# One engine instead of two for copying a head pair's output out of PSUM

**Profile.** The page is one execution under the profiler, slowest core; times in us unless marked ns, Lnnn a source line. Parts: engine busy times, 40 slices in busy tenths (PEclk is TensorE's granted clock), DMA queues, the critical chain, the costliest instruction groups (busy, mean ns, idle before and its releaser), DMA issues.

```text
span 863.8 us, 15425 instructions
## 1 busy us (share of the span) xinstructions
PE 760.2 (88%) x4432; PEld 662.0 (77%) x4433; DVE 553.7 (64%) x1542; ACT 455.5 (53%) x701; POOL 375.3 (43%) x427
## 2 busy tenths in 40 slices
PE   4598989998999899899899989898688898999982
PEld 3497988887788688788779868776467687888872
DVE  4775885865693784678478478768955644444463
ACT  3476736753873764586377368466434343444430
POOL 5413541365356246435625633523872532333453
PEclk9799999999999999999999999999899999999997
DMA  7001101110211111111121101333711323222564
GB/s 244 2 1 55 46 10 54 32 39 28 69 28 45 54 37 54 45 37 27 36 63 37 45 19 38 103 117 91 252 54 44 98 69 110 72 67 68 165 202 162
DMA packets 47144, 60.86 MB, mean 70 GB/s; under 512 B 10266, under 2 KB 35794, under 8 KB 47104
## 3 DMA queue, kind: packets, MB, share of 16 engines
q1 hardware_dynamic: 34736, 39.69, 16.2%
q0 software_dynamic: 4896, 12.35, 4.0%
q10 hardware_dynamic: 7472, 8.32, 3.0%
HBM read 43.35 MB, written 17.87 MB: 71 GB/s over the span
## 4 chain that ended last, share of the span: by engine, by line
PE 29%; issue 21%; DVE 15%; POOL 13%; DMA 9%; ACT 8%; SPq 4%; POOLq 0%; DVEq 0%; ACTq 0%
PE ps L1577 9%; POOL ot L694 4%; POOL expert_rows L683 3%; DMA recip<-sum_reciprocals 3%; DMA sum_reciprocals<-rsums 3%; PE ps L1675 2%; PE ps L1663 2%; PE ps L1850 2%; DVE qs L1245 2%; PE ps L1852 2%; PE ps L1851 2%; DVE prob L1174 2%; PE ps L1648 2%; PE ps L1649 2%; PE ps L1836 2%
## 5 line engine op out<-in xcount | busy, mean ns | idle before, releaser
L694 POOL TENSOR_TENSOR ot<-ring,recip 64x376 f32<-64x376 f32 x128 | 135.0, 1055 | 248.3 <-DMA recip<-sum_reciprocals 242.0
L889 ACT ACTIVATE prob<-ps 128x1488 f32<-128x1488 f32 x64 | 90.3, 1411 | 138.1 <-PE ps L1649 137.9
L1663 PE MATMUL ps<-prob,vo 128*128 128x376 f32 x256 | 107.4, 501 | 22.2 <-DVE ring L1159 21.7
L1648 PE MATMUL ps<-qs,kh 128*128 128x376 f32 (+2 forms) x384 | 109.6, 310 | 5.1 <-ACT prob L889 5.1
L1649 PE MATMUL ps<-qs,kl 128*128 128x376 f32 (+2 forms) x384 | 100.2, 297 | 0.0
L896 ACT ACTIVATE prob<-prob 128x1488 f32<-128x1488 f32 x64 | 92.6, 1447 | 1.7
L1850 PE MATMUL ps<-ew,fhh 128*128 x216 | 66.6, 309 | 13.9 <-DVE fhl L1503 11.1
L1648 PEld LDWEIGHTS ps<-qs,kh 128*128 128x128 f32 x384 | 73.6, 192 | 5.9 <-DVE qs L1245 2.9
L1577 PE MATMUL ps<-ew,fxh 128*128 x216 | 74.2, 426 | 3.1 <-issue 2.2
L1664 PE MATMUL ps<-prob,vo 128*128 128x248 f32 x256 | 75.5, 377 | 0.0
L1664 PEld LDWEIGHTS ps<-prob,vo 128*128 128x128 f32 x256 | 49.2, 192 | 32.8 <-issue 1.1
(11 more groups left out here) (245 smaller groups left out, 1922.3 us busy)
## 6 DMA issues: line engine op xcount, KB each, us to landing
recip<-sum_reciprocals SPq DMA_DIRECT2D x124, 94.0 KB, 2.7
xt_rows<-expert_rows SPq DMA_DIRECT2D x54, 129.0 KB, 2.1
x_sb<-x SPq DMA_DIRECT2D x7, 512.0 KB
ew<-w_in ACTq DMA_DIRECT2D x4, 512.0 KB, 4.0
ew<-w_out ACTq DMA_DIRECT2D x4, 512.0 KB, 5.0
ew<-w_in SPq DMA_DIRECT2D x4, 512.0 KB, 5.0
ew<-w_out SPq DMA_DIRECT2D x4, 512.0 KB, 6.2
sums<-ring SPq DMA_DIRECT2D x124, 1.5 KB
```

What stands on the lines that cost most here:

```text
L694: last = g.tensor_tensor(ot[rows, p, :], ring[rows, slot, half, :], recip[rows, slot, :], ALU.mult)
L889: s.activation(buf.rearrange("p (r c) -> p r c", r=3), ps[:, S_BANK:S_BANK + 3, 0:REG], ACT.Tanh, scale=SCALE / SOFTCAP).then_inc(capped, 1)
L1648: t_.matmul(dst, kh[:, g, cols], qs[:, half, j, kt * P:QW], start=True, stop=False)
L1663: t_.matmul(dst[:, 0:QW], vo[:, 0, g, :], r[:, 0:W0], start=True, stop=False)
```

**Timings so far.**

- median of 3 runs: 863.79 us (860.12 to 867.51)
- profiled execution, its own time: 865.58 us
- its span in the trace: 863.8 us
- PE busy: 760.2 us (88%)
- PEld busy: 662.0 us (77%)
- DVE busy: 553.7 us (64%)
- ACT busy: 455.5 us (53%)
- POOL busy: 375.3 us (43%)
- chain that ended last: PE 29%, issue 21%, DVE 15%, POOL 13%, DMA 9%, ACT 8%
- mean granted TensorE clock: 0.968

**Computes.**

```python
h = _L0_tok_ref(x, ...)                       # conv of stride 2, mean of the two frames, layer norm
h = h + _L0_attn_ref(_layernorm(h), Wq, Wk, Wv, Wo)
h = h + _L0_ffn_ref(_layernorm(h), wg1, bg1, wg2, w_in, w_out)   # top 2 of 8 experts
# attention, 16 query heads on 4 key heads, 8 batches of 375 tokens:
scores = jnp.einsum('bqhd,bkhd->bhqk', q, k) * SCALE
scores = SOFTCAP * jnp.tanh(scores / SOFTCAP)
mask = (j <= i) & (j > i - WINDOW)
p = jax.nn.softmax(jnp.where(mask, scores, NEG), axis=-1)
o = jnp.einsum('bhqk,bkhd->bqhd', p, v)
return o @ Wo.T
```

**Change tried.**

`raise_a` copies both banks in one operation of 2 x 376 = 752 columns, when both halves are multiplied. `raise_b` goes, with its calls. The two semaphores become one, so TensorE waits once, before the first half, and SyncE once.

```diff
-        raised = [sem(f"raised{i}") for i in range(2)]
+        raised = sem("raised")
...
             def spread_sums(n, slot):
 
-                sp.wait_ge(raised[0], n + 1)
+                sp.wait_ge(raised, n + 1)
                 sp.dma_start(sums[0:SR, slot, :], ring[64:65, slot, 0, :]).then_inc(sums_in[slot], 16)
-                sp.wait_ge(raised[1], n + 1)
                 sp.dma_start(sums[SR:2 * SR, slot, :], ring[0:1, slot, 1, :]).then_inc(sums_in[slot], 16)
...
             def raise_a(n, p):
 
-                act.wait_ge(pv_done, 2 * n + 1)
+                act.wait_ge(pv_done, 2 * n + 2)
                 if not isinstance(n, int) or n >= NR:
                     act.wait_ge(normed, n - (NR - 1))
-                s.activation(ring[:, p % NR, 0, :], ps[:, O_BANK, 0:QW], F).then_inc(raised[0], 1)
+                s.activation(ring[:, p % NR, :, :], ps[:, O_BANK:O_BANK + 2, 0:QW], F).then_inc(raised, 1)
...
-            def raise_b(n, p):
-
-                dve.wait_ge(pv_done, 2 * n + 2)
-                if not isinstance(n, int) or n >= NR:
-                    dve.wait_ge(normed, n - (NR - 1))
-                v.tensor_copy(ring[:, p % NR, 1, :], ps[:, O_BANK + 1, 0:QW]).then_inc(raised[1], 1)
-
...
                         before = (b - 1) * PAIRS
-                        if j in LATE_PAIRS:
-                            pair = LATE_PAIRS[j]
-                            raise_b(before + pair, pair)
                         if j == 2:
                             invert(before + PAIRS - 3, PAIRS - 3)
...
                     mask(n, p)
-                    if p >= LAG:
-                        raise_b(n - LAG, p - LAG)
...
                 slot_ = p % NR
-                dve.wait_ge(raised[0], n + 1)
-                dve.wait_ge(raised[1], n + 1)
+                dve.wait_ge(raised, n + 1)
...
                 pe.wait_ge(masked, n + 1)
                 buf = prob[:, p % NP_, :]
+                if not isinstance(n, int) or n >= 1:
+                    pe.wait_ge(raised, n)
                 for half in range(2):
                     g = 2 * (p // 4) + half
-                    if not isinstance(n, int) or n >= 1:
-                        pe.wait_ge(raised[half], n)
                     dst = ps[:, O_BANK + half, :]
```

More of the change, by code:

```diff
@@ L1453, in _ @@
             last_pair = BATCHES * PAIRS - 1
-            raise_b(last_pair - 1, PAIRS - 2)
             slots(Turn(BATCHES - 1))
@@ L1467, in _ @@
             invert_in_place(last_pair - 1, PAIRS - 2)
-            raise_b(last_pair, PAIRS - 1)
             invert_in_place(last_pair, PAIRS - 1)
```

**Estimate beforehand.** TensorE was taken to set the pace where the change acts, VectorE in the query stage. Gains of 2, 4 and some 0.6 us less 4 us lost made about 3 us won: 861 us, between 852 and 868.

**After the run.** Faster: a run takes 1.5% less time than it did.

The changed kernel took 850.08 us (median of 4 runs, 848.09 to 854.39) against 862.78 us for the kernel before (4 runs, 860.12 to 867.51). The ratio is 0.9853 with a 95% interval of 0.9822 to 0.9885: 1.5% faster, 12.7 us. The profiled execution took 850.96 us, with a span of 848.7 us.

A forecast was written before the change was run, and what follows sets the result against it.

The forecast's parts named there:

- the wait passes on at the fourth pair: TensorE's wait of about 2.2 us goes, but its transposes await VectorE behind GpSimd's rstd: 0.3 us a batch kept, 2 us.
- Most of the 21.7 us is one wait a batch: TensorE's 21.7 us waiting for VectorE's copy is mostly one wait of about 2.2 us a batch, at the fourth pair.
- The loss in the later pairs: TensorE's first half, right after ScalarE's longer copy, starts 0.32 us later twice a batch: 4 us lost.
- Query stage: VectorE is slowest there; the second of its two copies stands in its way for 0.55 us: 4 us won in 7 batches.
- ScalarE's price: ScalarE's copy of 752 columns takes about 0.79 us, 0.32 us more than its copy before the change.
- The bad case of 877 us: ScalarE's copy waits for both halves, delaying tanh and query splits: 20 us less 7 won; slower by over 1%, chance 0.14.
- the 7 won: Forecast gains: 2 us at the fourth pair, 4 us in the query stage, some 0.6 us in the last batch.
- The end: In the last batch VectorE's copy between two reciprocals goes: some 0.6 us won.

**Why the prediction was wrong.**

The forecast was 861 us, 3 us won, in a range of 852 to 868; the kernel took 850.08 us, 12.7 us less than before. Below, a stretch of the attention is told by ScalarE's tanh, of which there is one for each of the 8 pairs of a batch.

The main cause of the gain: TensorE (and, behind it, ScalarE) no longer waits for a copy that VectorE did late, behind a mask that nobody yet needed. It is shown by a kernel in which VectorE still does all its copies, with six of the eight in a batch only put ahead of the mask: it took 853.26 us against 865.95 us, ratio 0.9846 where the change has 0.9853, and TensorE's wait for the copy fell from 21.7 to 4.1 us. In part it won at other places than the change.

- **What held: the wait passes on at the fourth pair.** The forecast said that of the 2.2 us a batch there only some 0.3 us would be kept, because the transposes need a result of VectorE that waits for GpSimd (`rstd`, the factor of the layer norm). After the change TensorE waits there five times about 2.0 us for that result, 10.4 us in all where it was 11.2, and the stretch took 7.0 us instead of 7.2 where the clock was the same. The forecast counted 7 batches; there are five such waits. With the copy moved forward in that pair alone the kernel took 860.76 us against 864.49 us, 0.5% less.
- **The step that failed: all of the wait was treated as that one wait.** "Most of the 21.7 us is one wait a batch" was carried on into the sum as if it were all. It is five waits, 2.37 + 2.13 + 2.26 + 2.20 + 2.20 = 11.2 us. The other 10.5 us, ten waits of 0.2 to 1.9 us in the first batch and late in the others, entered the sum as nothing. From the eighth tanh of a batch to the first of the next, batches 2 to 7 had 4.5 us of them and became 4.9 us shorter; in the first batch, with 3.1 us of them, 1.8 us net were won. With the copy moved forward in all pairs but the fourth the kernel won 1.2%, 854.89 us against 864.49 us.
- **A path that the forecast did not have: the router's exponential.** VectorE made the exponential's input (`shifted`) right behind its copy, and ScalarE held the next tanh until then. From the sixth tanh to the seventh about 0.46 us went in most batches, 3.9 us in all; 1.1 of these are in the seventh batch, where one of the ten short waits stood too. With a spare operation of 547 ns left in the copy's place the stretch was as long as before (8.38 us against 7.93 with the change), and the kernel took 856.76 us against 865.95 us.
- **The loss in the later pairs was too large.** 0.32 us twice a batch, 4 us, was forecast. It came once a batch, +0.31 us from the seventh tanh to the eighth, about 2 us in 7 batches. At the last pair the forecast loss was a gain: up to 1.6 us, since VectorE's copy, not ScalarE's, was the late one there.
- **Query stage: 4 us forecast as won, from one copy of 0.55 us less a batch; the traces show about 1.5.** From the first tanh to the second, mean of batches 3 to 7, it is 8.75 us before and 8.64 with the change, 1.0 us less in all batches together. From the eighth to the next batch's first, batches 2 to 7 became 0.5 us shorter than TensorE's short waits there explain. With VectorE's copies of the query stage put back alone the kernel took 854.11 us against 865.95 us, ratio 0.9837, so the query stage was not what carried the gain. The forecast took VectorE for the slowest engine there. In the 14.00 us from its first key split (`kl`) to its first copy of the values (`vo`) ahead of the sixth batch, in the kernel before, TensorE is busy for 13.84 us and VectorE for 12.40, its two copies included (length, busy time of PE, PEld, DVE, ACT, POOL, clock, DMA share, GB/s):

```profile
381.69:395.69 14.00, 13.84 (x82) 12.47 (x81) 12.40 (x32) 10.05 (x19) 5.79 (x7) 1.00 0.15 42
```

So TensorE had next to no time to win there. With the copies put back the stretch from the first tanh to the second is 9.47 us, longer than in the kernel before, so that kernel does not tell what the change won there.

- **ScalarE's price held.** 0.79 us was forecast for 752 columns, 0.782 us measured, and the feared delay of everything on ScalarE did not come: before its tanh ScalarE still waited 120 us for the scores (135 us before). The bad case of 877 us was also added up wrongly: 0.32 us in 64 pairs and as much again is 41 us and not 20, which less the 7 won gives 898 us. Two operations in place of one gave 851.51 us against 865.95 us. The Trainium skill, "ScalarE: Activation LUTs", section "What ACT_TABLE_LOAD costs", gives 186 ns plus 0.833 ns a column for such an operation, an estimate of 812 ns for 752 columns and 499 ns for 376. The trace has 782 and 466 ns: the slope agrees (0.84 ns), and both are some 30 ns less.
- **The end.** 0.6 us was forecast for one copy less between two reciprocals; the stretch behind the last tanh shrank from 275.9 to 275.2 us.

Open: the 64th tanh comes 14.4 us sooner, and 4.7 of these lie between the second and third tanh, 2.7 of them in the second batch. There 1.5 us are clock: in the profiled execution of the kernel before that stretch of 8.9 us was granted 0.81 of the full clock, TensorE was busy for 6.68 us in it, and with the change it was granted 1.00 and TensorE was busy for 5.18 us. Only one execution of the kernel before was traced, so whether it often has the lower clock there is not known; all the other kernels that were run have the full clock there in theirs. The other 3.2 us are shorter waits of TensorE, mainly for VectorE's query splits. VectorE's freed time does not explain them, as the kernel with the spare operations in the copies' places has 4.8 us less there than the kernel before; their cause stays open.

**What to carry to other kernels.**

When a wait in the totals is a sum over several places, list each wait with its place before pricing it: for each, ask what the waiting engine needs next. Long waits can be worth little (another result is due at the same time) and short ones nearly their full length. An operation that frees a buffer for the busiest engine belongs in its engine's order ahead of work that is needed later; here swapping two calls gave 1.5% (853.26 us against 865.95 us), as much as moving the work to another engine.

**What the runs showed of the hardware.**

From the fifth tanh of a batch to the sixth, a stretch that holds TensorE's stop of about 2 us, its granted clock differed from batch to batch of one execution. From the windows view, one stretch a line: its length, then busy time of PE, PEld, DVE, ACT, POOL, the granted clock, DMA share, GB/s. The kernel before:

```profile
281.40:288.58 7.18, 5.05 (x31) 4.25 (x30) 6.55 (x22) 4.08 (x5) 1.73 (x3) 1.00 0.01 1
354.17:363.10 8.93, 6.67 (x31) 5.82 (x30) 7.55 (x24) 4.07 (x5) 1.86 (x3) 0.81 0.12 24
```

And the changed kernel:

```profile
343.64:350.63 6.99, 5.01 (x31) 4.22 (x30) 6.06 (x21) 4.38 (x4) 1.69 (x3) 1.00 0.01 1
414.20:422.37 8.17, 6.14 (x31) 5.25 (x30) 7.24 (x25) 4.39 (x5) 1.75 (x3) 0.84 0.05 13
```

For the same matmuls PE is busy up to 1.6 us longer, and the stretch is up to 1.8 us longer, where part of it ran at the lower level (1.2 instead of 2.4 GHz). That happened in two such stretches before and in three after, so it hid gains of the change there (from the fifth tanh to the sixth, batch 6 took 0.91 us more). In the profiled executions of the three kernels with the copy ahead of the mask all these stretches show 1.00; one of the three still had TensorE waits of 1.66 to 2.16 us there, so such a stop does not always bring the lower clock.

The same happened once at another place, from the second tanh to the third of the second batch. There TensorE had stopped for 2.24 us in the kernel before and for 1.05 us in the changed one:

```profile
109.83:118.75 8.92, 6.68 (x41) 6.47 (x40) 7.23 (x17) 2.86 (x2) 2.81 (x3) 0.81 0.09 23
```

```profile
108.04:114.27 6.23, 5.18 (x41) 4.96 (x40) 5.68 (x15) 2.86 (x3) 1.98 (x3) 1.00 0.11 33
```
